# Routing rows by DMA from the fifth expert tile on, and four changes of order, in a four-layer gated cross-attention and expert kernel

## The diff under test

- From tile 4 on no routing product is made. After the first tile three bf16 products with rows of the identity sum the three bf16 parts of the routing weights into one f32 row for each expert; ScalarE copies it to SBUF, a DMA writes it to memory, and for each tile two or more DMAs broadcast the rows of its experts to the partitions. `act(gate) * up` is then written over `up` in PSUM, and the second factor comes from SBUF.
- The router's tables are made while the norm waits for its root; layer 3's mean square comes from the norm's moments.
- The turned scores of the small-head attention go two units ahead of the product with the values, one unit at the head of a group; the turned maxima are copied one unit later.
- In the self-attention the scores of the second sequence follow the mix of the head before, and VectorE keeps that mix between the maxima of the two sequences.
- The key bounce of layer 3 (to memory and stacked back) is issued after the self-attention's first weights.

```diff
@@ Router
+    def tables(self, dve):
+        self.own.up(V.tensor_copy(self.work["weight"][:, :, E:E + 1], ...))
+        if self.name == "l3":
...
+    def mean_square(self, dve, norm):
+        settle(dve, own, V.tensor_tensor(ms[:], norm.moments[:, :, 1], norm.rstd, ALU.mult))
+        settle(dve, own, V.tensor_tensor(ms[:], ms[:], norm.rstd, ALU.mult))
+        V.tensor_scalar(ms[:], ms[:], RMS_EPS, None, ALU.add).then_inc(self.ms_ready.sem, 1)
@@ Router.vector
-            for t in range(TT):
-                settle(dve, own, V.tensor_tensor_reduce(
-                    out=square[:], in0=c.h[:, t, :], in1=c.h[:, t, :], scale=1.0, scalar=0.0,
-                    op0=ALU.mult, op1=ALU.add, accum_out=ms[:, t:t + 1]))
@@ ffn_stage
+            rows = flat(c.h[:])[0:32, 0:T]
+            routing = sb("routing", [P, SLOTS, T])
+            bounce = nc.dram_tensor(f"{name}_routing_bounce", [owners, T], F32, kind="Internal").ap()
@@ ffn_stage, SyncE
-            repeat(sp, SLOTS, J, SLOTS, load)
+            def spread_rows(j):
+                if j >= ROUTED + SLOTS:
+                    sp.wait_ge(multiplied.sem, multiplied.at(3 * (j - SLOTS) + 2))
+                owner = [min(u // per, owners - 1) for u in range(j * P, (j + 1) * P)]
+                edges = [p for p in range(1, P) if owner[p] != owner[p - 1]]
+                bounds = [0] + (edges if edges else [P // 2]) + [P]
+                for lo, hi in zip(bounds, bounds[1:]):
+                    row = bounce[owner[lo]:owner[lo] + 1, :]
+                    sp.dma_start(routing[lo:hi, j % SLOTS, :], row.broadcast_to([hi - lo, T]))\
+                        .then_inc(spread[j % SLOTS].sem, 16)
+            for j in (4, 5, 6):
+                load(j)
+            sp.wait_ge(router.kept.sem, router.kept.at(2))
+            sp.wait_ge(loaded_rows.sem, loaded_rows.at(16))
+            sp.dma_start(bounce, rows[0:owners]).then_inc(loaded_rows.sem, 16)
+            sp.wait_ge(loaded_rows.sem, loaded_rows.at(32))
+            spread_rows(4)
+            for j in range(7, J):
+                load(j)
+                spread_rows(j - 2)
+            for j in (J - 2, J - 1):
+                spread_rows(j)
@@ ffn_stage, TensorE
+            def sum_rows():
+                pe.wait_ge(multiplied.sem, multiplied.at(5))
+                for part in range(3):
+                    at = part * (experts + 1)
+                    last = nc.tensor.matmul(ps[0:owners, 7, :], c.ident_bf[0:router.R, at:at + owners],
+                                            c.weightT[0:router.R], start=part == 0, stop=part == 2)
+                last.then_inc(routed.sem, 1)
@@ gate_up
-                    pe.wait_ge(multiplied.sem, multiplied.at(j * 3 - 5))
+                    pe.wait_ge(multiplied.sem, multiplied.at(j * 3 - (4 if later(j, ROUTED + 2) else 5)))
@@ step
-                if not fp4:
-                    routing(j + 2, (phase + 2) % SLOTS)
+                if not fp4 and not later(j + 2, ROUTED):
+                    route(j + 2)
@@
                 step(0, 0)
-                repeat(pe, 1, J - 2, SLOTS, step)
+                sum_rows()
+                step(1, 1)
+                repeat(pe, 2, J - 2, SLOTS, step)
@@ ffn_stage, ScalarE
+                act.wait_ge(routed.sem, routed.at(4))
+                nc.scalar.copy(rows[0:owners], ps[0:owners, 7, :]).then_inc(router.kept.sem, 1)
                 repeat(act, 2, J - 2, SLOTS, step)
@@ ffn_stage, GpSimd
                 norm.gpsimd(pool)
+                router.gpsimd(pool)
                 pool.wait_ge(norm.normed.sem, norm.normed.at(TT))
                 for j in range(2):
                     cut(j, j)
-                router.gpsimd(pool)
@@ combine
+                product = up if later(j, ROUTED) else acted_buf[:, slot, :]
+                V.tensor_tensor(product, acted_buf[:, slot, :], up, ALU.mult).then_inc(multiplied.sem, 1)
                 dve.wait_ge(multiplied.sem, multiplied.at(j * 3 + 1))
+                if later(j, ROUTED):
+                    dve.wait_ge(spread[slot].sem, spread[slot].at((j - slot) * (32 // SLOTS)))
+                    weights = routing[:, slot, :]
+                else:
+                    dve.wait_ge(routed.sem, routed.at(j + 1 + j // 3))
+                    weights = ps[:, 6 + p, :]
+                V.tensor_tensor(hidden[:, p, :], product, weights, ALU.mult).then_inc(multiplied.sem, 1)
@@ small_head_attention, TensorE
             turned_scores(0)
+            turned_scores(1)
             for n in range(len(units)):
-                if n + 1 < len(units):
-                    turned_scores(n + 1)
                 if n < PLAIN_UNITS:
                     plain_scores(AHEAD + 2 * n)
+                for later in (n + 1, n + 2):
+                    first = later % KTILES == 0
+                    if later < len(units) and first == (later == n + 1):
+                        turned_scores(later)
                 mix(n)
@@ small_head_attention, ScalarE
-                if kt == 0 and n // KTILES + 1 < GROUPS:
+                if kt == 1 and n // KTILES + 1 < GROUPS:
                     keep_maxima(n // KTILES + 1)
@@ l2_linear_attention, SyncE
             start_loads(sp)
-            c.l3_context.bounce(sp)
@@ l2_self_attention, SyncE
                 sp.dma_start(w[:, s, QKV:PW], d["l2a_w"][s, :, QKV:PW]).then_inc(wo_loaded[s].sem, 16)
+            c.l3_context.bounce(sp)
             c.slots_free(sp)
@@ l2_self_attention, TensorE
                 if more:
-                    scores(h + 1)
+                    scores(h + 1, (0,))
                 mix(h, phase, more)
+                if more:
+                    scores(h + 1, (1,))
@@ l2_self_attention, VectorE
-                maxima(h)
+                maxima(h, 0)
                 if not static(h) or h >= 1:
                     keep_mixed(h - 1)
+                maxima(h, 1)
                 if more:
                     keep_k(h + 1)
```

More of the change, by code:

```diff
@@ L60 @@
 SLOTS = 4
+ROUTED = 4
 class Tally:
@@ L767, in __init__ @@
         self.work.update({n: sb(n, [P, TT, E + 1]) for n in ("weight", "rest")})
-        self.group_top, self.group_rank, self.square = sb("group_top", [P, TT, 4]), sb("group_rank", [P, TT, 4]), sb("square", [P, D])
+        self.group_top, self.group_rank = sb("group_top", [P, TT, 4]), sb("group_rank", [P, TT, 4])
         self.parts = sb("parts", [P, TT, 3, E + 1], BF16)
@@ L773, in __init__ @@
         self.scored, self.centred_ready, self.exped = (sem("router_" + n, 1) for n in ("scored", "centred", "exped"))
-        self.split, self.turned, self.kept = (sem("router_" + n, 1) for n in ("split", "turned", "kept"))
+        self.split, self.turned, self.kept = sem("router_split", 1), sem("router_turned", 1), sem("router_kept", 2)
         self.ms_ready, self.rms_ready = sem("router_ms_ready", int(scales)), sem("router_rms_ready", int(scales))
@@ L813, in gpsimd @@
                 .then_inc(self.rms_ready.sem, 1)
+    def tables(self, dve):
+        c, E, V, ms = self.c, self.E, self.nc.vector, self.work["ms"]
+        self.own.up(V.tensor_copy(self.work["weight"][:, :, E:E + 1], self.gate.unsqueeze(2).broadcast_to([P, TT, 1])))
+        if self.name == "l3":
+            for k in range(KT):
+                col = COL["router_scale"] + k
+                V.tensor_scalar(self.rw[:, k, :], c.routers[:, k, self.at:self.at + E], c.cols[:, col:col + 1], None,
+                                ALU.mult).then_inc(self.scaled.sem, 1)
+    def mean_square(self, dve, norm):
+        V, own, ms = self.nc.vector, self.own, self.work["ms"]
+        settle(dve, own, V.tensor_tensor(ms[:], norm.moments[:, :, 1], norm.rstd, ALU.mult))
+        settle(dve, own, V.tensor_tensor(ms[:], ms[:], norm.rstd, ALU.mult))
+        V.tensor_scalar(ms[:], ms[:], RMS_EPS, None, ALU.add).then_inc(self.ms_ready.sem, 1)
     def vector(self, dve):
@@ L819, in vector @@
         above, weight, rest = (self.work[n] for n in ("above", "weight", "rest"))
-        square = self.square
         centered, expd, group_top, group_rank = self.centered, self.expd, self.group_top, self.group_rank
@@ L835, in ranks @@
             settle(dve, own, V.tensor_reduce(out, lead, AX.X, ALU.add))
[L837 to L842, removed]
-            for t in range(TT):
-                settle(dve, own, V.tensor_tensor_reduce(
-                    out=square[:], in0=c.h[:, t, :], in1=c.h[:, t, :], scale=1.0, scalar=0.0,
-                    op0=ALU.mult, op1=ALU.add, accum_out=ms[:, t:t + 1]))
-            V.tensor_scalar(ms[:], ms[:], 1.0 / D, RMS_EPS, ALU.mult, ALU.add).then_inc(ms_ready.sem, 1)
         dve.wait_ge(scored.sem, scored.at(1))
@@ L934, in ffn_stage @@
                 c.slot_loads[j % SLOTS] += 1
-            selected = sb("sel", [P, J * P], BF16)
-            sel_loaded = sem("sel_loaded", 16)
+            per, experts = MOE[name][2], MOE[name][1]
+            owners = experts + int(name != "l3")
+            selected = sb("sel", [P, ROUTED * P], BF16)
```

(70 more changed lines are left out.)

## What the kernel has to compute

```python
# layers 1 and 3 attention: 16 heads of 16 features, 256 queries, 512 keys
scores = einsum('bhqd,bhkd->bhqk', qh, kh) / sqrt(hd)      # layer 1: causal
out = einsum('bhqk,bhkd->bhqd', softmax(scores), vh)
# layer 2 feed-forward begins with a causal self-attention: 16 heads of 128 features
scores = where(causal, einsum('bqhd,bkhd->bhqk', q, k) / sqrt(HD), -1e9)
x = x + einsum('bhqk,bhkd->bqhd', softmax(scores), v).reshape(b, s, H * HD) @ wo
# experts (layer 2; 1 and 3 alike): every expert is computed, weighted by its routing weight
probs = softmax(t @ gate_w.T); topv, topi = top_k(probs, K)
cw = zeros((T, E)).at[arange(T)[:, None], topi].add(topv / topv.sum(-1, keepdims=True))
hh = silu(einsum('td,eid->eti', t, eg_w)) * einsum('td,eid->eti', t, eu_w)
routed = einsum('eti,edi,te->td', hh, ed_w, cw)
# layer 3's router works on rms-normalised tokens
h = x * rsqrt(mean(x * x) + EPS) * D ** -0.5 * router_scale; logits = h @ gate_w
```

## Baseline

| | before |
|---|---|
| time, median of 3 runs | 832.78 us (832.17 to 833.94) |
| time of the profiled execution | 831.84 us |
| its span | 830.1 us |
| TensorE matmul busy | 779.9 us (94%) |
| VectorE busy | 521.9 us (63%) |
| ScalarE busy | 314.4 us (38%) |
| GpSimd busy | 245.2 us (30%) |
| mean granted TensorE clock | 0.994 of full speed |
| DMA | 52.36 MB, mean 63 GB/s |

### One profiled run, no edit

How to read it: one execution, slowest core, us unless ns; L and a number is a source line. 1 busy time by engine, 2 the same in 40 slices (tenths; PEclk the granted TensorE clock), 3 DMA queues, 4 the chain that set the end, 5 groups by cost and what they waited for, 6 DMA issues and landing times.

```text
span 830.1 us, 14185 instructions
## 1 busy us (share of the span) xinstructions
PE 779.9 (94%) x5084; PEld 571.2 (69%) x5084; DVE 521.9 (63%) x1156; ACT 314.4 (38%) x564; POOL 245.2 (30%) x149
## 2 busy tenths in 40 slices
PE   8988999999999999799999998999999989898998
PEld 4666888444578876488888886788886333447886
DVE  5687644677477566355566556875655777467754
ACT  1234443655543232243443333333332455513331
POOL 2614441310044344402222202244341300024441
PEclk9999999999999999899999999999999999999999
DMA  9801666000232104601111001222312000002310
GB/s 329 216 15 43 84 88 76 2 2 2 100 83 89 41 5 87 222 16 52 55 59 51 0 1 57 79 78 93 95 38 77 1 1 2 2 25 77 95 58 26
DMA packets 23140, 52.36 MB, mean 63 GB/s; under 512 B 3251, under 2 KB 7731, under 8 KB 23091
## 3 DMA queue, kind: packets, MB, share of 16 engines
q1 hardware_dynamic: 23091, 51.71, 22.8%
HBM read 49.01 MB, written 2.49 MB: 62 GB/s over the span
## 4 chain that ended last, share of the span: by engine, by line
PE 69%; DVE 12%; POOL 5%; ACT 5%; issue 4%; DMA 3%; SPq 1%; DVEq 0%; ACTq 0%; POOLq 0%
PE ps L1018 20%; PE ps L1029 11%; PE ps L1466 3%; PE ps L2141 3%; PE ps L1415 3%; PE ps L2104 3%; PE ps L2130 3%; PE ps L161 3%; PE ps L2057 2%; PE ps L2058 2%; PE ps L2059 2%; DMA k_stack<-in_fp_s 2%; PE ps L1002 1%; DVE l2a_mix_rest L2303 1%; DVE l2a_mix_top L2301 1%
## 5 line engine op out<-in xcount | busy, mean ns | idle before, releaser
L2184 POOL TENSOR_TENSOR l2a_w_rest<-l2a_w,l2a_w_top 128x1536 fp32r<-128x1536 f32 (+1 forms) x16 | 38.0, 2374 | 132.4 <-ACT l2a_w_top L2210 115.7
L336 POOL TENSOR_TENSOR norm_rstd<-norm_var,minus_half 128x4 f32<-128x4 f32 (+1 forms) x10 | 11.2, 1120 | 207.2 <-DVE norm_var L385 187.2
L1144 POOL TENSOR_TENSOR l2f_w_rest<-slots,l2f_w_top 128x768 fp32r<-128x768 f32 x25 | 47.8, 1916 | 64.9 <-ACT l2f_w_top L1076 54.6
L161 PE MATMUL ps<-zero_bf 128*128 128x512 bf16 x238 | 63.3, 401 | 2.9 <-POOL ones_row L190 2.9
L1576 DVE TENSOR_REDUCE l3x_top<-ps 128x1 f32<-128x512 f32 x64 | 42.5, 689 | 13.2 <-PE ps L1415 13.1
L1576 DVE TENSOR_REDUCE l1x_top<-ps 128x1 f32<-128x384 f32 x64 | 38.4, 622 | 17.9 <-PE ps L1419 17.6
L161 PEld LDWEIGHTS ps<-zero_bf 128*128 128x128 bf16 x238 | 23.3, 102 | 29.4 <-issue 6.6
L2295 DVE COPY l_kT<-ps 128x384 f32<-128x384 f32 x32 | 16.4, 553 | 42.6 <-PE ps L2116 42.6
L1144 POOL TENSOR_TENSOR l0f_w_rest<-slots,l0f_w_top 128x768 fp32r<-128x768 f32 x16 | 31.7, 1985 | 37.7 <-ACT l0f_w_top L1076 36.2
L1144 POOL TENSOR_TENSOR l3f_w_rest<-slots,l3f_w_top 128x768 fp32r<-128x768 f32 x16 | 30.6, 1917 | 38.8 <-ACT l3f_w_top L1076 33.0
L1076 ACT CAST l2f_w_top<-slots 128x768 fp32r<-128x768 f32 x25 | 20.7, 834 | 51.4 <-PE ps L1029 51.4
(11 more groups left out here) (466 smaller groups left out, 2367.3 us busy)
## 6 DMA issues: line engine op xcount, KB each, us to landing
slots<-in_moe_w SPq DMA_DIRECT2D x55, 384.0 KB, 3.1
l2a_w<-in_l2a_w SPq DMA_DIRECT2D x8, 768.0 KB, 4.5
k_stack<-in_fp_w SPq DMA_DIRECT2D x8, 384.0 KB, 12.5
k_stack<-l0x_k_bounce SPq DMA_DIRECT2D x12, 256.0 KB
l2a_w<-in_l2a_w SPq DMA_DIRECT2D x8, 256.0 KB, 3.0
z<-in_fp_s SPq DMA_DIRECT2D x4, 384.0 KB
k_stack<-in_fp_s SPq DMA_DIRECT2D x4, 384.0 KB
l0x_k_bounce<-l0x_k_parts SPq DMA_DIRECT2D x3, 512.0 KB, 4.5
```

The lines of the kernel that those rows point to most:

```text
L161: nc.tensor.matmul(c.ps[:, bank, :], c.zero_bf[:, 0:P], c.zero_bf[:], start=True, stop=True, skip_group_check=True)
L1144: nc.gpsimd.tensor_tensor(w_rest[:, slot, :], slots[:, slot, :], w_top[:, slot, :], ALU.subtract)\
L2184: nc.gpsimd.tensor_tensor(w_rest[:, slot, lo:hi], w[:, slot, lo:hi], w_top[:, slot, lo:hi], ALU.subtract).then_inc(cut.sem, 2)
```

## Expected

The prediction took TensorE, busy for 94% of the span, to bound the kernel. Its terms, 7.8 + 4 + 3 + 3.5 + 1 = 19.3 us, took 832.8 to about 813.5 us, range 807 to 821 us.

## Timing with the edit

New time over old: 0.9688, so faster.

The changed kernel takes 806.17 us (805.62 to 808.19, 4 runs); the kernel before took 832.47 us beside it (831.04 to 833.94, 4 runs). The ratio is 0.9688, 95% interval 0.9664 to 0.9713. The profiled execution of the changed kernel has a span of 803.8 us against 830.1 us.

A forecast was written before the change was run, and what follows sets the result against it.

The forecast's parts named there:

- The maxima in halves around the kept mix: Self-attention heads: VectorE's maxima split around the kept mix take 3 of TensorE's 4.3 us of waits for mix_rest.
- Routing rows by DMA in place of products: Expert stages: 43 tiles drop a 0.23 us product, 9.9 us, less about 2.1 us for short products; net 7.8 us.
- The feared late rows: Expert stages: broadcast rows come too late, a tile takes 5.2 us, kernel about 853 us; chance of slower 0.05.
- no other engine takes over: Expert tiles: VectorE's four operations of about 0.69 us and GpSimd's 1.92 us cut fit into 4.23 us.
- Weights of the self-attention: Before layer 2 self-attention: weights loaded first come about 4 us sooner, shortening TensorE's norm wait; 3.5 us shows.
- Layer 3 router: Router of layer 3: its change gives about 1 us.
- Small-head attention: Turned scores two units ahead and later maxima copies win back 4 of 5.4 + 3.9 us of waits for probabilities.

## Afterwards

### Why the prediction was wrong

The forecast was 813.5 us, 807 to 821; measured were 806.17 us. The direction held and each term went the way it was forecast, but the sum was 19.3 us and the span fell by 26.3 us. **The main cause of the outcome is TensorE's time on the critical path: 18.8 us from waits that the changes of order removed, with the slow clock behind two of them, and 7.0 us from routing products that it no longer makes.** The largest part of it is TensorE's new order in the heads of the self-attention. Undoing one part at a time gave the time back where the two traces had shown it: TensorE's order in the heads 7.1 us, the routing products 7.0 us, the weights put behind the key bounce again 3.6 us, the layer 3 router about 3 us, the order of the small-head attention 2.2 us in layer 3 and 1.0 us in layer 1. That is 24.0 of the 26.3 us; 1.8 us ahead of the self-attention and 0.5 us at the ends of the span were not given back by any of these.

The step that failed: "The maxima in halves around the kept mix should take 3 of the 4.3 us of waits for mix_rest." It stands for what the new order of the self-attention heads is worth, and the heads became 7.0 us shorter. The step was wrong in two ways.

- The size came from the list of waits. There a head shows 0.20 us before the projection; the starts of the instructions show what it costs. TensorE in the kernel before, and then in the changed one:

```profile
405.80 0.40 PE L2059 MATMUL ps<-h_top,l2a_w_rest 128*128 128x512 f32 x1
406.40 0.39 PE L2141 MATMUL ps<-l2a_w_top,l2a_mix_top 128*128 128x256 f32 x1 [0.20 <-DVE l2a_mix_rest L2303]
406.62 0.28 PE L2141 MATMUL ps<-l2a_w_rest,l2a_mix_top 128*128 128x256 f32 x1
```

```profile
386.62 0.40 PE L2116 MATMUL ps<-h_top,l2a_w_rest 128*128 128x512 f32 x1
386.86 0.28 PE L2198 MATMUL ps<-l2a_w_top,l2a_mix_top 128*128 128x256 f32 x1
386.97 0.28 PE L2198 MATMUL ps<-l2a_w_rest,l2a_mix_top 128*128 128x256 f32 x1
```

  From the last value product to the first projection product are 0.60 us before and 0.24 us after, and the second projection product follows 0.22 instead of 0.11 us later: 0.36 + 0.11 = 0.47 us a head by these starts, 0.45 us by the time from one head to the next (9.82 to 9.37 us), in 14 heads 6.3 us; the longest single wait fell from 1.5 to 0.7 us besides. The listed idle time counts only from the end of the matmul before, and a matmul of 0.40 us that is followed by another at once holds it up by 0.23 us only. Beside this the Trainium skill, page "TensorE: Matmul & The Clock Gate", section "Single matmul latency", has a formula for one bf16 matmul by which 256 columns take an estimated (398 + 256)/2.4 = 273 ns, and its section "Back-to-back issue gap" one by which 109 ns lie between the starts of two such matmuls. The rows here, of 4-byte operands, have 0.28 us, whose end is modelled, and 0.11 to 0.12 us from start to start, so the trace agrees.
- The reason was wrong too. The forecast gave the gain to VectorE's new order, as if its maxima stood in the way of the kept mix. In the kernel before, VectorE was idle ahead of the kept mix and waited for TensorE's mix:

```profile
414.75 0.69 DVE L2301 CAST l2a_mix_top<-ps 128x512 fp32r<-128x512 f32 x1 [0.59 <-PE ps L2130]
```

  With TensorE's old order and VectorE's new one a head took 9.82 us as before, and the kernel 813.1 us. What counts is that the mix comes before the second sequence's scores; the halved maxima, by the order of the instructions, only keep VectorE from waiting for those scores first; TensorE's order without them was not run.

The other terms, as forecast and as the traces of the two kernels have them:

- Routing rows by DMA in place of products: forecast 7.8 us, measured 7.0. A tile lost 4.46 - 4.24 = 0.22 us, 43 of them 9.5 us; the short sums hold each stage up by 0.73 to 0.75 us between the first down product and the next gate-and-up, 2.2 us, and 0.3 us stays unassigned. The feared late rows did not come: the broadcasts of 128 KB in layers 2 and 3 land in 3.3 us (median), and the lists of waits have none of VectorE or TensorE for them. That no other engine takes over held, but by little: the forecast counted four operations of VectorE of about 0.69 us a tile, and in layer 2 one of them took 1.97 us in the changed kernel, together 4.04 of 4.24 us.
- Weights of the self-attention: forecast 3.5 us, measured 5.42 between the two kernels and 3.6 by putting the key bounce ahead of the weights again. The forecast counted TensorE's listed wait of 4.4 us. It missed the clock behind it: in the kernel before the granted clock was 0.50 from 341.7 to 346 us, right after that wait, and in the same stretch of the changed kernel 1.00. From the last products of the linear attention to the self-attention's placing in the sums (matmuls that put the rows of `x` into the running sums) TensorE's idle time fell by 3.2 us (26.59 - 21.31 = 5.28 to 21.14 - 19.03 = 2.11), about what was forecast; the same 103 matmuls took 2.3 us less.
- Layer 3 router: forecast 1 us, measured 3.1: the wait of 1.6 us, and 1.5 us by the half clock that followed it. With the old order of the router the wait and the slow clock came back; with seven idle products in that wait as well, the clock stayed up and the 1.5 us did not come back.
- Small-head attention: forecast 4 us, measured 1.07 + 2.21 = 3.3. The waits for probabilities went almost wholly, but waits of 2.0 and 2.1 us for the rows of maxima, copied one unit later, came in their place, and in layer 1 a fall of the clock behind the last of these took 1.1 us back in three of the six traces that have the new order. That it did not fall in the trace of the changed kernel is luck, as far as these traces show.

Added up: heads +4.0, weights +1.9, router +2.1, routing -0.8, attention -0.7, together 6.5 us more than the 19.3 us forecast; the ends of the span have the last 0.5 us.

### What to carry to other kernels

A listed wait of a pipelined TensorE is not its price. In the heads the listed waits for `mix_rest` fell by 3.2 us (4.3 to 1.1) and the stretch by 7.0 us; in the layer 3 attention the waits listed for probabilities and rows of maxima fell by 5.4 - 0.5 - 2.0 = 2.9 us, and the stretch by only 2.2 us. Take the price of a wait from the starts of the instructions on its two sides against a place where it does not wait, and look at the granted clock of the few microseconds behind it. Where two engines pass work back and forth, look which of them is idle at the handover before deciding whose order to change. Seven idle products in one wait kept the clock up here, which was worth almost as much as the wait itself (1.5 against 1.6 us).

### What the hardware showed that was not expected

VectorE's cast of the hidden tile (`hid_top`), a line that the change does not touch, went from a median of 0.43 to 1.97 us in l2f (line of the kernel before, then of the changed one; count; shortest, median and longest in ns):

```profile
L1197 DVE CAST l2f_hid_top<-l2f_hidden x25: 426/427/1617, 529.3 to 631.9; 128x512 fp32r<-128x512 f32 x25
```

```profile
L1248 DVE CAST l2f_hid_top<-l2f_hidden x25: 426/1970/2059, 514.2 to 613.0; 128x512 fp32r<-128x512 f32 x25
```

Two rows of the changed kernel in l2f:

```profile
558.83 1.85 POOL L1189 TENSOR_TENSOR l2f_w_rest<-slots,l2f_w_top 128x768 fp32r<-128x768 f32 x1 [2.39 <-ACT l2f_w_top L1119]
558.90 2.05 DVE L1248 CAST l2f_hid_top<-l2f_hidden 128x512 fp32r<-128x512 f32 x1
```

The cast starts 0.07 us after GpSimd's cut of a weight tile and ends 0.27 us after it: it stands through the 1.85 us of the other. At the next tile it starts 0.18 us after the cut and ends 0.28 us after it. In the kernel before, the cut began when the cast was done and the subtraction behind it nearly so; in the changed kernel the two fall together tile after tile, in l3f too (median 1.92 us), but mostly not in l1f (median 0.43 us; there the subtraction behind the cast went from a mean of 0.87 to 1.20 us). With TensorE's routing products put back the mean in l2f is 0.50 us again. The Trainium skill, page "SBUF — State Buffer", section "SBUF: two separate sides", says that GpSimd shares a pair of ports to SBUF with VectorE instructions that run in a 2-port perf mode or have two SBUF inputs, and that the one that starts first holds the pair for its whole instruction while the other blocks. This trace fits that, since the cast ends behind the cut wherever it began; no view shows in which mode the cast runs. The longer cast costs nothing yet, since TensorE waits for no hidden tile in l2f, but VectorE's busy time in that stage went from 73.16 of 115.11 us to 99.25 of 111.28 us:

```profile
500.14:611.42 111.28, 109.44 (x609) 93.47 (x609) 99.25 (x113) 37.80 (x55) 45.12 (x25) 1.00 0.44 133
```

VectorE now needs 0.69 + 0.69 + 1.97 + 0.69 = 4.04 us of the 4.24 us of a tile, so little is left before it sets the pace.
